# Post-norm attention and mixture-of-experts layer: experts computed for all tokens against experts computed on slot tiles of routed tokens

### Which function is being tuned?

```python
def _L0_attn_ref(x, W_attn, b_attn, W_proj, b_proj, threshold, leak, steepness):
    ...
    att = jnp.where(causal[None, None, :, :], att, -jnp.inf)
    probs = jax.nn.softmax(att, axis=-1)
    ...
    fire = jax.nn.sigmoid(st * (probs - thr))
    lif_w = fire + lk * (1.0 - fire)
    mod = probs * lif_w
    mod = mod / (jnp.sum(mod, axis=-1, keepdims=True) + 1e-08)
    y = jnp.einsum('bhqk,bhkd->bhqd', mod, v)
    ...
def _L0_ffn_ref(x, W_in, b_in, W_gate, b_gate, W1, b1, W2, b2, W_out, b_out):
    ...
    h = x @ W_in + b_in
    t = h.reshape(B * S, -1)
    logits = t @ W_gate + b_gate
    probs = jax.nn.softmax(logits, axis=-1)
    topv, topi = jax.lax.top_k(probs, TOP_K)
    topv = topv / jnp.sum(topv, axis=-1, keepdims=True)
    route = jnp.zeros_like(probs).at[jnp.arange(t.shape[0])[:, None], topi].set(topv)
    mid = jax.nn.relu(jnp.einsum('nd,edh->neh', t, W1) + b1)
    eout = jnp.einsum('neh,ehd->ned', mid, W2) + b2
    moe_out = jnp.einsum('ne,ned->nd', route, eout)
    out = moe_out.reshape(B, S, -1) @ W_out + b_out
```

### Which lines change?

The experts are computed on slot tiles. For each sequence DVE and PE count the tokens of each expert and give every token two slots, one in a tile of each of its two experts; every expert's slots begin at a new tile, so 512 x 2 / 128 + 7 = 15 tiles of 128 slots always suffice. The tokens' hidden rows are turned back to token order and scattered to DRAM by eight indirect DMAs on POOL, read back in four groups of tiles and transposed. Each tile loads its expert's weights and bias (128 x 1028 float32 values) into one of three buffers, by a DMA whose address comes from a register; it does four up products, one minimum on DVE (the signs are turned so that the minimum is the relu with bias) and four down products, in plain float32. The results go to DRAM and come back to their tokens by eight indirect DMAs, are multiplied by the two routing weights on POOL, and are added on PE. The split of weights and input, the pieces, and the broadcast of the routing weights are gone. The chain of small DVE instructions in gating has 23 links where it had 10. SP's program is ordered by steps. The host packs W1, W2 and b1 into one array. The diff, cut to its core:

```diff
+TILES = T * 2 // P + E - 1
+SLOTS = TILES * P
+XG = 4
+NXG = -(-TILES // XG)
+WBUF = 3
+BIG = float(1 << 16)
+WROW = 2 * DM + NC
...
-SPLIT_H_AT = 98
-
-PIECE0_AT, PIECE_EVERY, DOWN_LAG = 98, 2, 6
-
-MIDV_LAG, MIDA_LAG, MIDP_LAG = 2, 1, 2
-T1B_AT = 116
-MOET_AT = PIECE0_AT + PIECE_EVERY * (PIECES - 1) + DOWN_LAG
...
+SLOT_AT, SCATTER_AT, XLOAD_AT = 95, 98, 105
+IDS_AT, WLOAD_AT = 106, 107
+
+TILE_AT = [111 + 15 * j // 4 for j in range(TILES)]
+RELU_LAG, DOWN_LAG, KEEP_LAG = 2, 5, 6
+XT_AT = [109, 125, 136, 154]
+POST_USES.update(xt0=XT_AT[0], xt1=XT_AT[1])
+T1B_AT, PACK_AT = 119, 120
+YSTORE_AT = [TILE_AT[min(XG * g + XG, TILES) - 1] + KEEP_LAG for g in range(NXG)]
+GATHER_AT, WEIGH_AT = 173, 176
+TAIL_USES = dict(xt2=XT_AT[2], xt3=XT_AT[3], routeT=170, moe=178, out=180)
...
+        wt = sb("wt", [P, WBUF, WROW])
...
+            def load_weights(it, lag, j):
+
+                sp.wait_ge(s_down, upto(it, lag, TILES, j - WBUF + 1))
+                sp.sem_inc(s_carry, 1)
+                e = sp.value_load(ids[0:1, j:j + 1], min_val=0, max_val=E - 1)
+                sp.dma_start(wt[:, j % WBUF, :], w_pack[bass.ds(e, 1)].rearrange("o p n -> (o p) n"))\
+                    .then_inc(s_wt[j % WBUF], 16)
+                if j == TILES - 1:
+                    sp.sem_inc(s_idsread, 1)
...
+                        if at == XLOAD_AT:
+                            sp.wait_ge(s_scat, upto(it, lag, 2 * NT * 16, 2 * NT * 16))
                             sp.sem_inc(s_carry, 1)
-                            sp.wait_ge(s_midg, upto(it, 2, PIECES // 2, NC * (e + 2) // 2))
-                        sp.dma_start(rb[:, e, :], r_dram[it - 1, e].rearrange("n t -> (n t)").partition_broadcast(P))\
-                            .then_inc(s_rb[e // 2], 16)
-                if attn:
-                    sp.wait_ge(s_scores, upto(it, 0, STEPS, 2 * GROUP * NT))
-                    load_stack(it, 3)
-                if first:
-                    sp.wait_ge(s_c2, 1)
-                    for n in range(NT):
-                        sp.dma_start(c2t[E * n:E * (n + 1), n, :], c2[:, :]).then_inc(s_c2ld, 16)
-                if nxt:
-                    store_parts(it)
-                if tail:
-                    sp.wait_ge(s_ln2, upto(it, 2, 1, 1))
-                    sp.dma_start(out_t[it - 2], osb[:, :, :]).then_inc(s_out, 16)
-                if nxt:
-                    sp.wait_ge(s_split_st, upto(it, 0, 96, 2 * 96))
-                    sp.sem_inc(s_carry, 1)
-                    for g in range(2):
-                        sp.wait_ge(s_scores, upto(it, 0, STEPS, (g + 3) * GROUP * NT))
-                        load_stack(it + 1, g)
+                            for g in range(NXG):
+                                n = min(XG, TILES - XG * g)
+                                sp.wait_ge(s_xgT, upto(it, lag, NXG, g - NXG + 1))
+                                sp.dma_start(xg[:, XG * g:XG * g + n, :],
+                                             x_dram[P * XG * g:P * (XG * g + n)].rearrange("(j p) d -> p j d", p=P))\
+                                    .then_inc(s_xg[g], 16)
+                        for j in range(TILES):
+                            if at == max(WLOAD_AT, TILE_AT[j] - 5):
+                                if j == 0:
+                                    sp.wait_ge(s_ids, upto(it, lag, 1, 1))
+                                    sp.sem_inc(s_carry, 1)
+                                load_weights(it, lag, j)
+                        for g in range(NXG):
+                            if at == YSTORE_AT[g]:
+                                n = min(XG, TILES - XG * g)
+                                sp.wait_ge(s_keep, upto(it, lag, NXG, g + 1))
+                                sp.sem_inc(s_carry, 1)
+                                sp.wait_ge(s_weigh, upto(it, lag, 1, 0 + 1))
+                                sp.dma_start(y_dram[P * XG * g:P * (XG * g + n)].rearrange("(j p) d -> p j d", p=P),
+                                             yb[:, XG * g:XG * g + n, :]).then_inc(s_yst[g], 16)
...
-                        for p in pieces_at(step + STEPS * lag - MIDP_LAG) if (post, tail)[lag - 1] else []:
-                            if p % 2:
-
-                                pool.wait_ge(s_relu, upto(it, lag, PIECES // 2, p // 2 + 1))
-                                if p % (2 * NC) == 1:
-                                    pool.wait_ge(s_rb[p // (2 * NC)], upto(it, lag, 32, 32))
-                                g.tensor_tensor(mid[:, p % MIDRING, :], mid[:, p % MIDRING, :], rb[:, p // NC, :], ALU.mult)\
-                                    .then_inc(s_midg, 1)
+                    if post and step == SCATTER_AT - STEPS:
+                        pool.wait_ge(s_route, upto(it, 1, 1, 1))
+                        pool.wait_ge(s_ht, upto(it, 1, 1, 1))
+                        for n in range(NXG):
+                            pool.wait_ge(s_xg[n], upto(it, 1, 16, 0))
+                        if isinstance(it, int) and it == 1:
+                            pool.wait_ge(s_big, 32)
+                        pool.sem_inc(s_carry, 1)
+                    for n in range(NT):
+                        if post and step == SCATTER_AT + n - STEPS:
+                            for k in range(2):
+                                g.indirect_dma_start(x_dram, bass.IndirectOffsetOnAxis(ap=sidx[:, k, n:n + 1], axis=0),
+                                                     htok[:, n, :], None).then_inc(s_scat, 16)
+                    if tail and step == GATHER_AT - 2 * STEPS:
+                        for n in range(NXG):
+                            pool.wait_ge(s_yst[n], upto(it, 2, 16, 16 + 1))
+                        pool.wait_ge(s_pack2, upto(it, 2, 1, 1))
+                        pool.wait_ge(s_moeT, upto(it, 2, 1, 0 + 1))
+                        pool.sem_inc(s_carry, 1)
+                        for n in range(NT):
+                            for k in range(2):
+                                g.indirect_dma_start(gat[:, k, n, :], None, y_dram,
+                                                     bass.IndirectOffsetOnAxis(ap=gidx[:, k, n:n + 1], axis=0))\
+                                    .then_inc(s_gat, 16)
+                    if tail and step == WEIGH_AT - 2 * STEPS:
+                        pool.wait_ge(s_gat, upto(it, 2, 2 * NT * 16, 2 * NT * 16))
+                        g.tensor_tensor(gat[:, :, :, :].rearrange("p k n c -> p (k n) c"), gat[:, :, :, :].rearrange("p k n c -> p (k n) c"),
+                                        pack2[:, NT * (E + 2):PACK].unsqueeze(2).to_broadcast([P, 2 * NT, C]), ALU.mult)\
+                            .then_inc(s_weigh, 1)
...
-                                act.wait_ge(s_up, upto(it, lag, PIECES, p + 1))
-                                act.wait_ge(s_down, upto(it, lag, PIECES, p - MIDRING + 1))
-                                a.activation(mid[:, p % MIDRING, :], up_bank(it, lag, p), ACT.Relu,
-                                             bias=vcol[:, p:p + 1]).then_inc(s_relu, 1)
...
+                            if (post, tail)[lag - 1] and step + STEPS * lag == YSTORE_AT[g]:
+                                n = min(XG, TILES - XG * g)
+                                act.wait_ge(s_down, upto(it, lag, TILES, min(XG * (g + 1), TILES)))
+                                act.wait_ge(s_yst[g], upto(it, lag, 16, 0 + 1))
+                                a.activation(yb[:, XG * g:XG * g + n, :].rearrange("p j c -> p (j c)"), dnbank[:, 0:C * n],
+                                             ACT.Copy, scale=-1.0).then_inc(s_keep, 1)
+                            if (post, tail)[lag - 1] and step + STEPS * lag == XT_AT[g]:
+                                n = min(XG, TILES - XG * g)
+                                act.wait_ge(misc_filled, misc_use(it, f"xt{g}"))
+                                act.wait_ge(s_up, upto(it, lag, TILES, XG * (g - 1)))
+                                a.activation(xgT[:, g % 2, 0:n, :].rearrange("p j c -> p (j c)"), misc[:, 0:P * n],
+                                             ACT.Copy, scale=-1.0).then_inc(misc_emptied, 1)
+                                act.wait_ge(misc_emptied, misc_use(it, f"xt{g}"))
+                                act.sem_inc(s_xgT, 1)
...
-                            v.scalar_tensor_tensor(mid[:, p % MIDRING, :], up_bank(it, lag, p), nb1[:, p:p + 1],
-                                                   rb[:, p // NC, :], ALU.max, ALU.mult).then_inc(s_mid, 1)
+                        for j in tiles_at(step + STEPS * lag - RELU_LAG) if (post, tail)[lag - 1] else []:
+
+                            dve.wait_ge(s_up, upto(it, lag, TILES, j + 1))
+                            dve.wait_ge(s_down, upto(it, lag, TILES, j - MIDRING + 1))
+                            v.tensor_tensor(mid[:, j % MIDRING, :, :], upbank[:, :].rearrange("p (c s) -> p c s", s=P),
+                                            wt[:, j % WBUF, 2 * DM:WROW].unsqueeze(2).to_broadcast([P, NC, P]), ALU.min)\
```

(166 more changed lines are left out.)

206 lines of the change are left out of this document (105 added, 101 removed).

### Where does the old version spend its time?

The page is one execution under the profiler, slowest core; times in us unless marked ns, Lnnn a source line. Parts: engine busy times, 40 slices in busy tenths (PEclk is TensorE's granted clock), DMA queues, the critical chain, the costliest instruction groups (busy, mean ns, idle before and its releaser), DMA issues.

```text
span 1027.9 us, 19453 instructions
## 1 busy us (share of the span) xinstructions
PE 875.6 (85%) x5273; PEld 550.4 (54%) x5273; DVE 701.2 (68%) x1798; ACT 694.7 (68%) x1702; POOL 603.4 (59%) x752
## 2 busy tenths in 40 slices
PE   2676777998898988888998988899888988898896
PEld 1445444665565655555555555555555655565553
DVE  2676876778767776868758677777767777763432
ACT  3796977887676768676677777677677777662211
POOL 3674645766566656656567656667476755562242
PEclk9998987999999999999999999999999999999998
DMA  2701103100211003210030003110031002000200
GB/s 78 219 16 44 31 26 99 47 27 27 83 48 53 5 23 98 56 28 26 6 124 26 28 26 98 35 50 26 1 114 41 17 26 87 23 1 1 83 10 11
DMA packets 38889, 47.93 MB, mean 47 GB/s; under 512 B 5820, under 2 KB 25479, under 8 KB 38791
## 3 DMA queue, kind: packets, MB, share of 16 engines
q1 hardware_dynamic: 38790, 46.95, 15.3%
HBM read 38.39 MB, written 8.52 MB: 46 GB/s over the span
## 4 chain that ended last, share of the span: by engine, by line
PE 55%; DVE 20%; issue 14%; ACT 8%; POOL 1%; DVEq 1%; ACTq 0%; SPq 0%; POOLq 0%
PE dnbank L984 15%; PE upbank L971 11%; PE tbank L921 8%; PE misc L934 6%; PE sbank L1001 5%; ACT ering L672 4%; DVE modt L723 4%; DVE nmax L862 4%; ACT tring L600 2%; PE sbank L971 2%; DVE mid L787 2%; PE sbank L1003 2%; PE misc L944 2%; DVE osb L762 1%; DVE t L762 1%
## 5 line engine op out<-in xcount | busy, mean ns | idle before, releaser
L486 POOL TENSOR_TENSOR ering<-ering,rden 128x512 f32<-128x512 f32 (+3 forms) x512 | 358.5, 722 | 332.6 <-DVE rden L713 332.4
L672 ACT ACTIVATE ering<-sbank,nmax 128x512 f32<-128x512 f32 (+3 forms) x512 | 268.0, 527 | 92.5 <-DVE nmax L862 80.1
L600 ACT ACTIVATE tring<-tbank,hb,hs 128x512 f32<-128x512 f32 (+1 forms) x384 | 263.5, 709 | 84.7 <-PE tbank L921 71.2
L862 DVE TENSOR_REDUCE nmax<-sbank 128x1 f32<-128x512 f32 (+3 forms) x512 | 237.5, 485 | 117.7 <-PE sbank L1003 116.0
L723 DVE SCALAR_TENSOR_TENSOR modt<-tring,ha,tbank 128x512 f32<-128x512 f32 (+1 forms) x384 | 249.2, 649 | 76.3 <-ACT tring L600 63.8
L984 PE MATMUL dnbank<-mid,w2s 128*128 128x512 f32 x512 | 269.0, 608 | 2.7 <-DVE mid L787 1.6
L921 PE MATMUL tbank<-ident,ering 128*128 128x128 f32 x1280 | 209.4, 282 | 0.2 <-POOL ering L486 0.2
L1001 PE MATMUL sbank<-kstack,qstack 128*128 128x512 bf16 (+3 forms) x512 | 145.1, 316 | 71.6 <-ACT ering L672 50.8
L971 PE MATMUL upbank<-hTh,w1h 128*128 128x512 f32 x224 | 171.6, 766 | 32.5 <-DVE mid L787 19.3
L513 POOL TENSOR_TENSOR mid<-mid,rb 128x512 f32<-128x512 f32 x128 | 163.1, 1274 | 57.5 <-ACT mid L611 57.5
L921 PEld LDWEIGHTS tbank<-ident,ering 128*128 128x128 f32 x1280 | 148.8, 146 | 32.4 <-issue 9.6
(11 more groups left out here) (126 smaller groups left out, 813.5 us busy)
## 6 DMA issues: line engine op xcount, KB each, us to landing
rb<-route_scratch SPq DMA_DIRECT2D x64, 256.0 KB, 3.8
qstack<-q_scratch SPq DMA_DIRECT2D x192, 32.0 KB
q_scratch<-qpart SPq DMA_DIRECT2D x24, 128.0 KB, 2.4
k_scratch<-kpart SPq DMA_DIRECT2D x24, 128.0 KB, 2.3
kstack<-k_scratch SPq DMA_DIRECT2D x32, 96.0 KB
xa<-L_attn_x SPq DMA_DIRECT2D x8, 256.0 KB, 3.0
kstack<-k_scratch SPq DMA_DIRECT2D x32, 64.0 KB
rb<-L_ffn_W SPq DMA_DIRECT2D x1, 2048.0 KB, 14.5
```

The source lines that it names most:

```text
L486: g.tensor_tensor(e, e, rden[:, h % ERING, i:i + 1].to_broadcast([P, w]), ALU.mult).then_inc(s_prob, 1)
L600: a.activation(tring[:, n % TRING, 0:w], tbank[:, c, 0:w], ACT.Tanh, bias=hb[:, h:h + 1], scale=hs[:, h:h + 1]).then_inc(s_tanh, 1)
L672: a.activation(ering[:, h % ERING, P_OFF[q]:P_OFF[q] + w], sbank[:, (CHUNKS * h + Q_BANK[i]) % 2, Q_COL[i]:Q_COL[i] + w], ACT.Exp, bias=nm ...
L862: v.tensor_reduce(nmax[:, h % ERING, i:i + 1], sbank[:, (CHUNKS * h + Q_BANK[i]) % 2, Q_COL[i]:Q_COL[i] + w], AX.X, ALU.max, negate=True). ...
```

### How fast was the old version?

| | |
|---|---|
| time, median of 3 runs | 1027.18 us |
| span of the profiled execution | 1027.9 us |
| PE busy | 875.6 us (85%) |
| DVE busy | 701.2 us (68%) |
| ACT busy | 694.7 us (68%) |
| POOL busy | 603.4 us (59%) |
| DMA traffic | 47.93 MB, mean 47 GB/s |
| the chain that ended last, by engine | PE 55%, DVE 20%, issue 14%, ACT 8% |
| the chain by its costliest lines | PE L984 15%, PE L971 11% and 2%, PE L921 8% |

### What did the forecast say?

The prediction took PE to bound the kernel before and DVE after. A period 17 us shorter, seven times, saves 119 us and the end adds 35: 1027 - 119 + 35 = 943 us, 8 times in 10 between 900 and 1005.

### What happened to the run time?

Slower: a run takes 15.7% more time than it did.

The changed kernel takes 1189.86 us (median of 4 runs, 1187.59 to 1190.92) against 1027.14 us before: 1.157 times the time, 95% interval 1.155 to 1.159, 163 us slower.

A forecast was written before the change was run, and what follows sets the result against it.

The forecast's parts named there:

- their bursts 11 us a period: On POOL, the sixteen indirect DMAs come in bursts that delay normalisation, so a period of 101 us was expected, not 90.
- PE falls by about 44 us a sequence: On PE, experts cost 83 us a sequence before, 31 us after, plus some 8 us; PE falls to some 60.
- the turns, counts and sums: On PE, the turns of tokens, the counting and the final sums were to add some 8 us.
- PE bounds the kernel, so the period falls until DVE bounds: In the steady part, PE stops being the bound; DVE becomes it, staying near 88 us a sequence.
- The indirect DMAs cost POOL about what left: On POOL, sixteen indirect DMAs and one large product cost about as much as the 16 products removed, 20 us.
- the case for slower: An indirect DMA holds POOL well over 2 us; POOL's queue bounds, period near 118 us, 1060 us total; chance slower 0.10.
- The end grows by 35 us: After attention, serial slots, scatter and reload ahead of the weights, and store, gather and weighing behind, add some 35 us.
- the weight transfers: At the end, loading a tile's 526 KB of weights takes 3.8 us, 57 us for 15 tiles.

### Why was the prediction wrong?

The prediction said 943 us (900 to 1005), 84 us faster; the kernel became 163 us slower, 1189.86 against 1027.14 us. Two steps failed. The indirect DMAs were taken to cost POOL what left it, and their bursts 11 us a period; with the waits on them they cost 137 us in all. And PE's saving was taken to be 44 us a sequence and to shorten the period; without the indirect DMAs the period stayed at 119 us. Of the 247 us between forecast and time, 137 belong to the indirect DMAs, and 110 remain without them.

**The main cause of the slowdown is that the tokens' way through memory runs over POOL: sixteen indirect DMAs a sequence, crowded into a third of each period, on an in-order engine that attention and the final sums wait for.** With them left out, the waits for their rows too, and everything else of the change kept, the kernel took 1053 us (one run), 137 of the 163 us less. The same number of indirect DMAs put alone into the kernel before, with nobody reading their rows, took it from 1027 to 1111 us, 84 us more. Moving the final sums later gave back 54 us of the changed kernel. The two together, 138 us, agree with the 137 us of the whole, though they come from different kernels.

**"PE falls by about 44 us a sequence": wrong by a factor of three to four.** I added the durations of a piece's three up products and its down product, 2.6 us. Matmul records overlap. After the end of attention, PE of the kernel before shows the starts:

```profile
945.15 0.80 PE L971 MATMUL sbank<-hTh,w1h 128*128 128x512 f32 x1
...
945.78 0.40 PE L971 MATMUL sbank<-hTl,w1h 128*128 128x512 f32 x1
...
946.02 0.39 PE L971 MATMUL sbank<-hTh,w1l 128*128 128x512 f32 x1
...
946.25 1.02 PE L984 MATMUL dnbank<-mid,w2s 128*128 128x512 f32 x2
...
946.71 0.80 PE L971 MATMUL upbank<-hTh,w1h 128*128 128x512 f32 x1
```

From one piece to the next it is 1.56 us, so 32 pieces cost 50 us, not 83. The second and the third up product start 0.24 us before the next record; the 0.80 us of a piece's first product seem to contain the end of the down product ahead of it. In the changed kernel the starts of an up and a down group and the next work are 0.89 us apart each, so 15 tiles cost 27 us (31 forecast):

```profile
1036.10 1.06 PE L1059 MATMUL upbank<-xgT,wt 128*128 128x128 f32 x8
1036.99 1.06 PE L1068 MATMUL dnbank<-wt,mid 128*128 128x128 f32 x8
1037.89 1.06 PE L1047 MATMUL misc<-wp,turned 128*128 128x128 f32 x8
```

That leaves 23 us, less the turns, counts and sums, estimated at some 8 us: about 15 us. Without the indirect DMAs PE's busy time in a period fell by 11 us, from 104 to 93 us. This is a period of the kernel before, and one of the changed kernel without its indirect DMAs (stretch, PE, PEld, DVE, ACT, POOL, granted clock, DMA):

```profile
411.00:528.60 117.60, 103.97 (x627) 65.57 (x631) 85.41 (x221) 84.55 (x207) 73.38 (x91) 0.99 0.15 46
```

```profile
534.30:653.60 119.30, 93.19 (x765) 75.91 (x776) 87.35 (x243) 79.08 (x203) 57.05 (x78) 0.94 0.38 114
```

By the Trainium skill (Perfetto Trace Analysis, its opening note on judging how close a kernel is to roofline) matmul busy time is a bad metric because matmuls are pipelined; the trace agrees, with 2.6 us of summed durations in a spacing of 1.56 us.

**"PE bounds the kernel, so the period falls until DVE bounds": only half true.** With two of the three up products left out of the kernel before, PE was busy 99 us less and the kernel 57 us faster. PE time was worth a little over half its size. By that share the 11 to 15 us a sequence would be worth some 50 to 70 us, an estimate. Without the indirect DMAs not even that appeared: the period was 119.3 us against 119, and the last row maximum started 6 us later. A part of what PE saved turned into waiting for the exponentials, which run on ACT behind DVE's row maxima. These are PE's waits for them ahead of the score products between 300 and 900 us (us in total, times, longest), in the kernel before, with two of the three up products left out, and in the changed kernel without its indirect DMAs:

```profile
PE sbank L1001 <- ACT ering L672: 16.9, 19, 1.3
```

```profile
PE sbank L1000 <- ACT ering L672: 32.5, 35, 2.0
```

```profile
PE sbank L1078 <- ACT ering L739: 57.2, 45, 3.6
```

In the last of these the sums also ran partly at the lower clock (0.68 and 0.64 in the 15 us around them), and DVE had the longer gating chain. Between 300 and 900 us the granted clock was 0.99 before, 0.87 in the changed kernel and 0.92 without its indirect DMAs. How much each of these costs was not measured, so why nothing was won there stays open in part.

**"The indirect DMAs cost POOL about what left": right in sum, and the wrong question.** They take 20 us a sequence, as did the sixteen products of 1.27 us, and POOL's busy time in a period stayed at 73 us. But the products lay four steps apart, and the indirect DMAs lie in two groups of 10 us, with the splits of q and k in between. With the final sums moved later, POOL was busy for 35 of the 43 us from the first scatter to just behind the weighing, the other engines for 24 to 26 us, and PE waited 35 us between 300 and 900 us for rows that POOL had still to normalise. A mean of 60% had hidden a stretch of over 80%. I had allowed 11 us a period for this, on top of a period of 90 us that PE's saving was to give. The shape of one burst mattered little: spreading the scatter over eight steps instead of four gained 6 us in all, which the two intervals do not separate from nothing. Moving a DVE comparison out of POOL's backlog gained nothing. Whether the time comes back when the indirect DMAs are spread over the whole period was not run.

**The wait that the sum did not have.** PE came to the final sums 6.5 us after the start of the gather, while the eight indirect DMAs, the queued normalisations and the weighing take 14.4 us. PE stood idle for 7.7 to 9.3 us in each of six steady sequences and then did the sums in 7.3 us at a granted clock of 0.50; ACT waited 14 us. With the weighing, the sums and what follows them four steps later, and nothing else changed, the kernel took 1136.25 us, 54 us less, and the sums 4.2 us. I named this wait only in the case for slower, which gave 1060 us, and there with an indirect DMA of well over 2 us. It took 0.96 us, and the placement was enough.

**"The end grows by 35 us": 53 us.** The terms were right in kind, but the 35 us had no sum behind them. A tile's weights took 3.4 us (3.8 forecast, from 526 KB where the profile's unit gives 514.0), and loading weights only once made the end 16 us shorter. Without the indirect DMAs the end took 131.8 us, 18 us more than before the change. These are PE's longest waits behind attention, in the changed kernel: for the reloaded rows, the first weights, the gather of the sequence before, and the last gather. The profile names no releaser for the last two; POOL's weighing ended at 1093.3 and 1167.9 us, right ahead of them.

```profile
1074.08 1.08 PE L1144 MATMUL misc<-ident,xg 128*128 128x128 f32 x4 [9.36 <-DMA xg<-slot_in]
1079.60 2.05 PE L1059 MATMUL upbank<-xgT,wt 128*128 128x128 f32 x8 [4.44 <-DMA wt<-L_ffn_W_pack]
1093.37 0.76 PE L1155 MATMUL misc<-rT,c2t 32*128 32x128 f32 x2 [11.72 <-issue]
...
1168.02 0.76 PE L1155 MATMUL misc<-rT,c2t 32*128 32x128 f32 x2 [16.91 <-issue]
```

What held within some per cent: DVE's work (92 us of a period, forecast 88), ACT's (79 us), the weight transfers and the time of POOL's new work.

### What carries over to other kernels?

Cost pipelined matmuls by the distance between starts in a stretch where PE runs without waits, never by adding the durations of records. When work moves to an in-order engine at 60% mean load, lay the new work into that engine's timeline, beside what is queued there, and ask who waits behind it: 20 us of work in a third of the period is not paid by idle time that lies elsewhere. A consumer of an indirect DMA round trip belongs behind the whole of the trip, queued work included.

### What did the runs show of the hardware?

An indirect DMA of 128 rows held POOL for 0.96 us, 0.94 to 1.08 in the steady part, plus 0.3 us to the next, for scatter and gather alike, and for rows of 256 as of 512 bytes.

A DVE comparison of 1x105 elements with both inputs in SBUF took 4.18 us, to 564.4 us, while POOL's tensor operations ran back to back from 559.32 to 564.3 us; away from them it took 0.25 us.

```profile
560.23 4.18 DVE L934 TENSOR_TENSOR ecmp<-jrow,base 1x105 f32<-1x105 f32 x1
```

The Trainium skill (SBUF — State Buffer, "SBUF: two separate sides") states an exclusive lock: a DVE operation with two SBUF inputs against a GpSimd (POOL) operation that reads SBUF, the loser blocked in full. The trace agrees, and shows besides that one instruction can be blocked through a whole chain of POOL operations.
